# Products that nobody reads, issued in TensorE's pauses ahead of the two expert loops of a graph convolution with a mixture of experts

## The edit

A helper issues products of one 128x128 part of W1 with 512 columns of W1 into a bank of y_ps; nobody reads the result. It is called behind the convolution (11), behind the last transposes (2), the last logits (4) and the last counts (24); ahead of the second loop's rounds (38), behind the transposes of each round (2) and behind the last counts (20); and behind the transposes of each of the first expert's three gathers, in both loops (5). Three waits order these products against the readers of the bank and the writers of W1.

```diff
+            def idle(n):
+                for _ in range(n):
+                    pe.matmul(y_ps[:, 1, :], W1[:, 0, 0:P], W1[:, 0, 0:512], start=True, stop=True)
...
                 if i >= 1:
                     logits(i - 1)
+            pe.wait_ge(s_x1, n_tiles - 1)
+            pe.wait_ge(s_w1l, CH)
+            idle(11)
             turn_z(n_tiles - 1)
+            idle(2)
             logits(n_tiles - 1)
+            idle(4)
             running(0, NQ - 1)
+            idle(24)
...
                 if L > 0:
                     pe.wait_ge(s_yt, M * first)
+                    pe.wait_ge(s_w1l, CH * (first + 1))
+                    idle(38)
                     for i in range(n_tiles + 1):
                         n = n_tiles * L + i
                         if i < n_tiles:
                             turn_z(n)
+                            idle(2)
                         if i >= 1:
                             logits(n - 1)
                         for q, tiles in enumerate(groups):
                             if i == min(tiles[-1] + 4, n_tiles) and q < NQ - 1:
                                 running(L, q)
                     running(L, NQ - 1)
+                    idle(20)
                 for t in range(M):
                     turn_x(first, t)
+                    idle(5)
```

## What the kernel has to compute

```python
x = x + adj @ (layernorm(x) @ weight) + bias
z = layernorm(x)
for _ in range(2):
    xe = z * rsqrt(mean(z * z) + 1e-6) * norm_w
    macro = softmax(xe @ w_macro.T)           # 4 groups, the best 2 are kept
    micro = softmax(xe @ w_micro[g].T)        # 2 experts in a group, the best 1 is kept
    combine = ...                             # [tokens, 8], two entries in a row are not zero
    h = silu(einsum('td,efd->tef', xe, w1))
    y = einsum('tef,edf->ted', h, w2)
    z = z + einsum('ted,te->td', y, combine)
out = x + z
```

## Where the time went without the edit

| what | value |
|---|---|
| median of 3 runs | 855.9 us (855.1 to 855.96) |
| profiled execution: its own time | 857.25 us |
| profiled execution: span | 855.4 us |
| mean granted TensorE clock | 0.918 of full speed |
| TensorE matmuls busy | 768.0 us, 90% |
| VectorE busy | 527.1 us, 62% |
| ScalarE busy | 341.9 us, 40% |
| first stretch: end of the convolution's last logits to the first hidden product | 153.15 to 180.01 us |
| second stretch: last product of the first loop's experts to the first hidden product | 460 to 522.23 us |

### Profiler output for the unedited kernel

How to read it: one execution, slowest core, us unless ns; L and a number is a source line. 1 busy time by engine, 2 the same in 40 slices (tenths; PEclk the granted TensorE clock), 3 DMA queues, 4 the chain that set the end, 5 groups by cost and what they waited for, 6 DMA issues and landing times.

```text
span 855.4 us, 10784 instructions
## 1 busy us (share of the span) xinstructions
PE 768.0 (90%) x3851; PEld 679.6 (79%) x3851; DVE 527.1 (62%) x956; ACT 341.9 (40%) x602; POOL 243.2 (28%) x177
## 2 busy tenths in 40 slices
PE   5999999369999999999995957999993999999995
PEld 4778788268989989889894946798993989889894
DVE  6846875558668677686653254776864147686641
ACT  4424433424445436444362432444541225444350
POOL 0000000105374463644625010515433012432502
PEclk9999999669999999999998556999996599999998
DMA  7755465617887977879758311856672045666213
GB/s 240 148 192 197 173 212 181 220 58 241 187 184 214 211 204 178 191 237 194 174 149 172 125 32 57 250 142 161 194 185 88 2 122 146 182 207 168 52 26 37
DMA packets 56669, 135.51 MB, mean 158 GB/s; under 512 B 13888, under 2 KB 13888, under 8 KB 56592
## 3 DMA queue, kind: packets, MB, share of 16 engines
q1 hardware_dynamic: 40592, 102.27, 35.3%
q0 software_dynamic: 16000, 32.23, 22.7%
HBM read 104.13 MB, written 30.35 MB: 157 GB/s over the span
## 4 chain that ended last, share of the span: by engine, by line
PE 76%; DVE 12%; issue 4%; DMA 3%; ACT 2%; DVEq 1%; POOL 1%; POOLq 0%; ACTq 0%
PE h_ps L798 10%; PE h_ps L800 10%; PE h_ps L799 10%; PE y_ps L843 8%; PE y_ps L841 8%; PE y_ps L842 8%; PE xt_ps L663 4%; DVE W L863 4%; PE y_ps L668 4%; PE y_ps L670 4%; PE y_ps L669 4%; PE h_ps L695 2%; DMA xin<-z_rows,idx 2%; DVE hT L863 1%; DVE xin L1076 1%
## 5 line engine op out<-in xcount | busy, mean ns | idle before, releaser
L798 PE MATMUL h_ps<-area,W 128*128 128x384 f32 x512 | 173.5, 339 | 2.9 <-issue 2.9
L799 PE MATMUL h_ps<-area,W 128*128 128x384 f32 x512 | 173.2, 338 | 0.0
L800 PE MATMUL h_ps<-area,W 128*128 128x384 f32 x512 | 173.0, 338 | 0.0
L863 DVE TENSOR_TENSOR W<-raw,W 128x1024 fp32r<-128x1024 f32 (+1 forms) x132 | 156.9, 1203 | 19.2 <-ACT W L499 19.2
L499 ACT CAST W<-raw 128x1024 fp32r<-128x1024 f32 (+1 forms) x132 | 130.1, 1035 | 80.9 <-PE y_ps L843 78.9
L424 POOL DMA_INDIRECT xin<-z_rows,idx x48 | 61.1, 1274 | 338.0 <-DVE idx L918 328.0
L841 PE MATMUL y_ps<-W,hT 128*128 128x512 f32 x384 | 152.0, 396 | 2.0 <-issue 2.0
L843 PE MATMUL y_ps<-W,hT 128*128 128x512 f32 x384 | 150.2, 391 | 0.0
L842 PE MATMUL y_ps<-W,hT 128*128 128x512 f32 x384 | 149.8, 390 | 0.0
L428 POOL DMA_INDIRECT out<-y_out,idx_out x48 | 78.1, 1628 | 131.2 <-DMA out<-y_out,idx_out 80.7
L563 ACT ACTIVATE tmp<-h_ps 128x384 f32<-128x384 f32 x128 | 63.0, 492 | 120.8 <-PE h_ps L800 120.2
(11 more groups left out here) (163 smaller groups left out, 984.9 us busy)
## 6 DMA issues: line engine op xcount, KB each, us to landing
raw<-w SPq DMA_DIRECT2D x128, 512.0 KB, 5.3
raw<-adj_t SPq DMA_DIRECT2D x11, 704.0 KB, 4.3
z_rows<-zbuf SPq DMA_DIRECT2D x22, 256.5 KB, 3.5
cb<-counts SPq DMA_DIRECT2D x16, 352.0 KB, 5.7
raw<-x SPq DMA_DIRECT2D x11, 256.0 KB, 3.1
half<-x SPq DMA_DIRECT2D x11, 256.0 KB, 2.6
out<-half SPq DMA_DIRECT2D x11, 256.0 KB, 3.9
hT<-z_rows SPq DMA_DIRECT2D x11, 256.0 KB, 5.8
```

What stands on the lines that cost most here:

```text
L798: pe.matmul(dst, w1_part(0, kd, fb), xT[0][:, kd, :], start=(kd == 0), stop=False)
L799: pe.matmul(dst, w1_part(0, kd, fb), xT[1][:, kd, :], start=False, stop=False)
L800: mm = pe.matmul(dst, w1_part(1, kd, fb), xT[0][:, kd, :], start=False, stop=(kd == KD - 1))
L863: dve.tensor_tensor(dst, src, hi.bitcast(F32), ALU.subtract).then_inc(ready, 1)
```

## Timing with the edit

Run time went down by 1.7%.

| what | before | after |
|---|---|---|
| median | 855.5 us (854.89 to 855.96, 4 runs) | 842.23 us (840.04 to 856.83, 4 runs) |
| ratio | | 0.9834, 95% interval 0.9812 to 0.9856 |
| profiled execution, its own time | 857.25 us | 840.04 us |
| its span | 855.4 us | 838.2 us |
| mean granted TensorE clock | 0.918 | 0.967 |

The change makes the kernel faster by 1.7%. The third experiment's trace shows where an execution can lose that much time.

What follows compares the result with a forecast made beforehand. Ahead of both loops TensorE was taken to set the time or wait for a chain of other engines, its clock at half. Terms -9.3 - 1.5 - 1.0 = -11.8 us gave 844 us, range 838 to 857.

Steps and rivals of the forecast that it cites:

- rows of the first experts: First expert's gathered rows, both loops: clock expected to fall at the late third one, perhaps only in first loop; -0.5 us each.
- Rounds and counts in the second loop: Second loop's routing: eleven rounds at full clock save 8.3 us, counting about 2, copies may take back 1; -9.3 us.
- First stretch up to the tokens found: Ahead of the first loop: only the last transposes and logits are on the path and gain from the clock; -1.5 us.
- if the clock held: First experts' rows, each loop: the better case, in which the clock does not fall there; some -2.5 us each.
- The other side: Second loop's rounds: clock falls all the same, added products cost 9.4 us and some 4 more; 867 us; slower 0.12.

Runs made afterwards that it cites:

- third experiment: The changed kernel without the five products behind each transpose of the first expert's three gathers, in both loops; 848.19 us, ratio 0.9906 against the kernel before.

## Review

### Why the prediction was right, and where it missed

The prediction said 844 us, 838 to 857, by clock alone; measured were 842.23 us. Its sum was -11.8 us, the medians are 13.3 apart and the two profiled executions 17.2, since the one before was 1.75 us above its kernel's median and the one after 2.2 below. The mechanism was right; that the number came so near is in part luck. In the profiled executions the rows of the first experts gave 2.7 us more than their terms, the rounds 0.8 less, and two things that the prediction did not have another 3.1: gathered rows that landed sooner, and a pause that was gone, both told of below.

The main cause: the added products keep TensorE at full clock (2.4 instead of 1.2 GHz) through the second loop's routing. There TensorE is the engine that sets the time, and it had run all the rounds at a granted clock of 0.50. A round of transposes and logits fell from 2.45 to 1.75 us although it now has 0.47 us of added products in it, and the way from the first transpose to the tokens found from 36.55 to 28.07 us, 8.5 of the 17.2 us between the two profiled spans. Two runs show that it is the clock and not the products' presence. With the five products behind each of the first expert's transposes left out, one traced execution ran the same rounds, with the same products in them, at 0.50 up to the last: 3.31 us each, and 43.24 us to the tokens found. With 46 products ahead of the rounds but none in them, the traced rounds took 1.28 us at full clock and 2.45 us once it had fallen, in one execution. That execution also shows which products do the most: the way to the tokens found took 29.4 us, so that 7.1 of the 8.5 us were there without the two in each round. Its kernel's median was 849.67 us all the same; the traced execution (849.67 us too) lost its time behind the routing: it was 5.9 us longer than the one with 46 products and the two, though both had found the tokens at 498 us, and 3.9 us of that is a pause that is told of below.

The Trainium skill says in "TensorE: Matmul & The Clock Gate", section "What's actually happening": "the default state is throttled, and activity releases the throttle." The traces agree for wide products: in the first loop of the changed kernel the clock was at 0.50 from 176 to 178 us and at 0.93 in the next 2 us, behind five of them and the first hidden products. For transposes and logits they do not: before the change TensorE was busy with them from 480 to 500 us without a gap, and the clock stayed at 0.50. There the measurement decides.

Step by step:

- Rounds and counts in the second loop, predicted -9.3 us: measured -8.5. The round came out as forecast, 1.75 against "about 1.7". What is missing lies behind the rounds. Up to the end of the last logits 30.4 us became 21.2, -9.2; from there to the tokens found 6.1 us became 6.9. VectorE, no faster than before, was still busy with the group before when the last logits ended and took them up 0.8 us later, and the last count waited 2.2 us for it in both traces. The clock falls there, at 489 us.
- First stretch up to the tokens found, predicted -1.5: they were found at 163.76 us before and at 162.20 us after, -1.56.
- Rows of the first experts, predicted -0.5 us for each loop: this term was mis-sized. In the first loop the clock did fall at the third transpose, as said, and the five products outlasted the wait for the operands by 0.5 us; but the hidden products reached full clock under 1 us after they began, where they had taken over 5 us before. From the third transpose to the second expert's first, 28.17 us became 26.90: -1.3. In five other traces with the fives in the first loop the same way took 26.65 to 26.90 us, four times, and 28.08, once. In the second loop, where the prediction had said "perhaps", the clock did not fall; the pause ahead of the third gather's rows was 1.66 us and not over 2. From the third transpose to the second expert's last, 35.21 us became 31.29; up to 1.5 us of that is the pause told of below, and -2.4 is left. That is what the prediction had priced at -2.5 "if the clock held". With the fives alone taken out, the same two ways lasted 28.71 and 34.18 us; less 1.3 and 0.5 us of pauses like the one told of below, that is still 0.5 and 2.4 us longer than with them.
- Two stretches, each for itself: with the products of the first stretch and the first loop's fives alone the kernel took 851.39 us and began the second stretch 4.16 us earlier. Nothing was given back, although the first loop's experts lie between. Not all of it is the clock's: 1.6 us of it are gathered rows that landed sooner, as 1.3 us are in the changed kernel, and no term of the prediction has them.
- The other side, "the clock falls among the rounds all the same", priced at 867 us: it can happen. One execution in four took 856.83 us, at a mean clock of 0.946. It was not traced, but an execution without the fives was in which the rounds ran at half clock: from the first transpose to the tokens found it lost 6.7 us against the kernel before, not 9.4 and more, since the clock was back by the last logits; and the first loop gave 4.1 us in the changed kernel's trace, not 2. The traces point to the pause between the 38 products and the landing of z, which the prediction left at 1.8 us (8.7 of a 10.5 us wait) and did not weigh: the clock held over 1.45 us, and was lost behind 1.85 and 2.21 us in two variants. With 46 products and no pause five runs of five lay between 839.67 and 843.8 us. That the length of the pause alone decides is not shown, and elsewhere it does not: ahead of the third row block, with five wide products behind it, the clock held for good over 2.20 us in one trace, and in two others it was still 1.00 behind 2.78 and 2.18 us and fell 0.8 and 1.5 us later, with TensorE at work.

Not foreseen at all: before the change TensorE stood still for 2.0 us early in the y products of the second loop's first expert, with nothing that the profile shows to wait for; after it, it did not. Up to 1.5 us of the gain in the profiled execution lie there. It does not hang on the clock: the pause was gone with the first stretch's products alone, where that expert still began at half clock, and in two variants without products in the rounds there was one, 2.5 us long where the expert began at full clock and 3.9 us long where it began at half. The lines before the change and in these two variants, with 38 and with 46 products ahead of the rounds:

```profile
544.71 0.39 PE L841 MATMUL y_ps<-W,hT 128*128 128x512 f32 x1 [2.03 <-issue]
540.84 0.50 PE L858 MATMUL y_ps<-W,hT 128*128 128x512 f32 x1 [2.49 <-issue]
534.12 0.47 PE L856 MATMUL y_ps<-W,hT 128*128 128x512 f32 x1 [3.87 <-issue]
```

What causes it stays open. It means that times of two variants that lie 2 to 4 us apart cannot be told apart by their clock without the traces.

### What to carry to other kernels

Where TensorE is busy with transposes and narrow products and the granted clock still reads 0.50, as here in the second loop's routing, these took twice as long as at full clock (2.45 and 1.28 us a round). Wide products that nobody reads, put into the wait ahead of them and among them, gave 8.5 of 36.6 us back, where TensorE set the time; in one trace those ahead alone gave 7.1. It is safer to let them cover the whole pause ahead of such a stretch, by the longest arrival of the data and not by the median one: eight more products left the median at 842 us here, and none of five executions was long, which may still be chance. Behind a stretch, look at which pauses stay: with the clock at half there, the next expert's first hidden products took 5 us to reach full clock before the change and under 1 us in the changed kernel's trace, with the five products ahead of them. And read a variant's trace before its median: a median near the forecast hid here that the time was lost in another place.

### What the runs showed of the hardware

- Transposes and logits back to back, without added products, ran for six rounds (8.6 us) at full clock behind 46 wide products, and then at 0.50 to their end, without a pause in them, in one traced execution.
- Started at half clock, six rounds with two wide products in each ran at 0.50, and the clock rose in the seventh, at 492 us, in one traced execution; the five runs of that kernel spread from 843.85 to 861.47 us.
- A pause of TensorE of 1.45 us left the clock up in the changed kernel, one of 1.85 us and one of 2.21 us did not in two variants, all in the same place, ahead of the second loop's rounds. In another place the clock held over a longer one: ahead of the third row block of the second loop it was 1.00 behind 2.20 us and stayed there, in the variant with 38 products and bare rounds (timeline of TensorE; the five products take 1.41 us, as at full clock).
- The fall need not lie in the pause: in the variant with the first stretch's products alone the clock was 1.00 through a pause of 2.78 us and the transposes behind it, and fell at 175.3 us, among the five products (2.12 us instead of 1.40).

```profile
518.24 0.63 PE L663 MATMUL xt_ps<-ident,xin 128*128 128x128 f32 x4 [2.20 <-DVE area L878]
518.62 1.41 PE L681 MATMUL y_ps<-W 128*128 128x512 f32 x5
174.47 0.63 PE L663 MATMUL xt_ps<-ident,xin 128*128 128x128 f32 x4 [2.78 <-DVE area L877]
174.86 2.12 PE L681 MATMUL y_ps<-W 128*128 128x512 f32 x5
```

The first two lines are of the variant named first, the last two of the other.
